# Attention and a mixture of experts for eight sequences: the last one computed with all experts

**Profile.** How to read it: one execution, slowest core, us unless ns; L and a number is a source line. 1 busy time by engine, 2 the same in 40 slices (tenths; PEclk the granted TensorE clock), 3 DMA queues, 4 the chain that set the end, 5 groups by cost and what they waited for, 6 DMA issues and landing times.

```text
span 425.8 us, 9188 instructions
## 1 busy us (share of the span) xinstructions
PE 345.7 (81%) x2832; PEld 309.8 (73%) x2832; DVE 238.5 (56%) x683; ACT 177.1 (42%) x436; POOL 228.3 (54%) x488
## 2 busy tenths in 40 slices
PE   0766868999979999899999996829999889599610
PEld 0666758899979999799997986729888667477400
DVE  3421976585764758586858793715645623145413
ACT  2553053354462543534446433303466546355300
POOL 8540277576573576868467887725620300247643
PEclk9988969899996999999999997658999989799855
DMA  7399989799491446672762012410254734468643
GB/s 229 56 153 205 162 181 124 270 137 239 82 144 33 68 91 117 113 112 75 116 94 104 14 44 85 146 49 2 91 170 126 248 125 128 129 181 275 178 142 105
DMA packets 61043, 54.76 MB, mean 129 GB/s; under 512 B 5508, under 2 KB 56836, under 8 KB 60804
## 3 DMA queue, kind: packets, MB, share of 16 engines
q1 hardware_dynamic: 57924, 45.78, 50.7%
q0 software_dynamic: 3072, 8.39, 6.3%
HBM read 31.61 MB, written 22.54 MB: 127 GB/s over the span
## 4 chain that ended last, share of the span: by engine, by line
PE 46%; POOL 19%; issue 11%; DMA 10%; DVE 7%; SPq 3%; ACT 3%; POOLq 1%; DVEq 0%; ACTq 0%
PE bank L987 13%; PE bank L891 9%; PE bank L1045 7%; POOL raw L686 6%; DMA QS<-parts_d 5%; POOL xs_d L671 4%; SPq L434 3%; PE bank L1057 3%; DMA KS<-parts_d 3%; PE bank L974 2%; PE bank L1036 2%; PE bank L956 2%; DMA raw<-ys_d,back_i 2%; PE bank L928 2%; POOL fold L638 1%
## 5 line engine op out<-in xcount | busy, mean ns | idle before, releaser
L987 PE MATMUL bank<-VB,PT 128*128 128x68 f32 x768 | 102.5, 287 | 10.8 <-issue 8.9
L987 PEld LDWEIGHTS bank<-VB,PT 128*128 128x128 f32 x768 | 97.8, 204 | 12.5 <-issue 9.0
L546 ACT ACTIVATE PT<-bank 128x384 f32<-128x384 f32 x128 | 57.6, 489 | 107.2 <-PE bank L977 92.7
L726 DVE TENSOR_REDUCE nmax<-bank 128x12 f32<-128x384 f32 x128 | 64.5, 553 | 10.6 <-PE bank L959 10.4
L686 POOL DMA_INDIRECT raw<-ys_d,back_i x32 | 30.9, 966 | 53.4 <-issue 42.6
L1045 PE MATMUL bank<-wgu_sb,xgt 128*128 x184 | 52.3, 409 | 6.0 <-issue 4.1
L638 POOL TENSOR_TENSOR fold<-oblk 128x128 f32<-128x128 f32 x64 | 29.1, 455 | 37.7 <-DVE oblk L736 34.3
L1045 PEld LDWEIGHTS bank<-wgu_sb,xgt 128*128 128x128 f32 x184 | 32.8, 199 | 14.6 <-issue 10.1
L956 PE MATMUL bank<-KS,QS 96*128 96x256 bf16 x128 | 37.2, 291 | 7.6 <-DMA KS<-parts_d 3.6
L733 DVE RECIPROCAL linv<-bank 128x24 f32<-128x24 f32 x64 | 19.5, 305 | 39.1 <-PE bank L987 39.0
L736 DVE TENSOR_TENSOR oblk<-bank,linv 128x384 f32<-128x384 f32 x64 | 35.7, 558 | 6.5 <-POOL o_sb L647 4.4
(11 more groups left out here) (143 smaller groups left out, 804.9 us busy)
## 6 DMA issues: line engine op xcount, KB each, us to landing
parts_d<-parts SPq DMA_DIRECT2D x16, 384.0 KB, 2.9
QS<-parts_d SPq DMA_DIRECT2D x48, 128.0 KB, 5.9
KS<-parts_d SPq DMA_DIRECT2D x48, 128.0 KB, 5.6
xg<-xs_d SPq DMA_DIRECT2D x46, 128.0 KB, 2.1
ys_d<-y_sb SPq DMA_DIRECT2D x46, 128.0 KB, 2.0
xs_d<-zeros SPq DMA_DIRECT2D x18, 128.0 KB, 2.0
x_all<-x SPq DMA_DIRECT2D x8, 256.0 KB, 8.8
wgu_sb<-wgu SPq DMA_DIRECT2D x8, 256.0 KB, 8.0
```

What stands on the lines that cost most here:

```text
L546: nc.scalar.activation(PT[u % NPT][:, k % 2, :], bank[BANK["B", b, k]][:, 0:SC], ACT.Exp, scale=SCALE)\
L726: nc.vector.tensor_reduce(nmax[b % 2][:, 0:NC_, k], bank[BANK["A", b, k]][:, 0:SC] .rearrange("p (c s) -> p c s", s=BS), AX.X, ALU.max, ne ...
L987: last = pe.matmul(o[:, at:at + PW], PT[u % NPT][:, n, src:src + P], v[:, t, 2 * k + n, :], start=True, stop=True)
```

**Timings so far.**

| what | value |
|---|---|
| time, median of 3 runs (lowest, highest) | 435.91 us (420.68, 838.24) |
| time of the profiled execution | 427.56 us |
| its span | 425.8 us |
| TensorE matmuls (PE) busy | 345.7 us (81%) |
| VectorE (DVE), ScalarE (ACT), GpSimd (POOL) busy | 238.5, 177.1, 228.3 us |
| mean granted clock of TensorE | 0.90 of full |
| DMA packets | 61043, of them 56836 under 2 KB |

**Reference program.**

```python
x = x + _L0_attn_ref(_layernorm(x, axis=-1), L0_attn_Wq, L0_attn_Wk, L0_attn_Wv, L0_attn_Wo)
x = x + _L0_ffn_ref(_layernorm(x, axis=-1), L0_ffn_router_gate, L0_ffn_expert_gate_up, L0_ffn_expert_down)
...
scores = jnp.einsum('bhsd,bhjkd->bhsjk', q, kb) * SCALE
...
w = jax.nn.softmax(scores.astype(jnp.float32), axis=-1)
w = w * include[None, None, :, :, None]
out = jnp.einsum('bhsjk,bhjkd->bhsd', w, vb)
norm = jnp.sum(w, axis=(-2, -1), keepdims=False)[..., None]
return out / (norm + 1e-06)
...
probs = jax.nn.softmax((hs @ router_gate.T).astype(jnp.float32), axis=-1)
topk_scores, topk_idx = jax.lax.top_k(probs, TOP_K)
topk_scores = topk_scores / jnp.sum(topk_scores, axis=-1, keepdims=True)
...
for e in range(NUM_EXPERTS):
    inter = inter + jnp.where(m, x, 0) @ expert_gate_up[e]
gate = inter[..., 0::2]
up = inter[..., 1::2]
h = (up + UP_SCALE) * jax.nn.silu(gate * GATE_SCALE)
for e in range(NUM_EXPERTS):
    out_rows = out_rows + jnp.where(m, h, 0) @ expert_down[e]
out = jnp.zeros_like(hs).at[token_slots].add(out_rows * scores_sorted[:, None])
```

**Modification.** Batch 7 isn't routed: all eight experts are computed for its 256 tokens, with the tokens as the moving side for gate and up (dg) and as the rows for down (dd), and VectorE adds each expert's result with the token's weight for it, zero for six of eight. The routed sets are batches 0 to 4 (27 tiles) and 5 and 6 (15 tiles). The expert numbers of six tiles are packed in one integer, and TensorE's queue reads 5 and 3 integers and unpacks them by shift and mask. Scatters and gathers are single units in GpSimd's list, with their index copies apart. `parts_d` is laid out so that a piece read from it for the stack holds eight heads of a dimension, 4 KB, and 9 transfers instead of 12 load a batch; batch 0 loads in halves. The order lists of all engines are new: attention of batch 7 stands among the tiles of the first set.

```diff
-GROUPS = ((0, 1, 2, 3, 4, 5), (6, 7))
+GROUPS = ((0, 1, 2, 3, 4), (5, 6))
+
+DENSE = 7
...
+PACK = 6
+WORDS = [-(-n // PACK) for n in TILES]
...
-                    for r in range(len(part_of)):
-                        src = parts_d[b, n, :, part_of[r], :].rearrange("(h d) s -> d h s", d=HD)
-                        sp.dma_start(stk[b % NSTACK][HD * r:HD * (r + 1), :, :], src).then_inc(stack_loaded[b % NSTACK], 16)
+                    arrived, some = (half_loaded[b][k], slice(k, k + 1)) if b < EARLY else (stack_loaded[b % NSTACK], slice(0, KT))
+                    src = parts_d[b, n].rearrange("t p (d a) s -> (p d) t (a s)", d=HD)[:, some, :]
+                    dst = stk[b % NSTACK][:, :, :].rearrange("r (t a) s -> r t (a s)", t=KT)[:, some, :]
+                    row = 0
+                    for first, each in runs:
+                        sp.dma_start(dst[row:row + HD * each, :, :], src[HD * first:HD * (first + each), :, :]).then_inc(arrived, 16)
+                        row += HD * each
...
-                if stage == "sc":
+                if stage == "rw":
                     pool.wait_ge(place_step, 3 * (b + 1))
                     stand_alone(pool)
                     nc.gpsimd.tensor_copy(row_i[:, b, :, :], row_f[:, b, :, :]).then_inc(row_known, 1)
                     pool.wait_ge(row_known, b + 1)
...
+                if stage == "sc":
+                    r, t = k // TT, k % TT
+                    if k == 0:
+                        pool.wait_ge(xn2_done, TT * (b + 1))
+                    nc.gpsimd.indirect_dma_start(
+                        xs_d[group_of(b)], bass.IndirectOffsetOnAxis(ap=row_i[:, b, r, t:t + 1], axis=0),
+                        xn2[b % 2][:, t, :], None).then_inc(scattered[b % 2], 16)
...
+                if stage == "da":
+                    src = bank[BANK["dg", b, k]]
...
+                    nc.vector.scalar_tensor_tensor(out=dgs[k % 2], in0=dth[k % 2], scalar=1.0, in1=src[:, 0:S],
+                                                   op0=ALU.add, op1=ALU.mult).then_inc(dgs_done, 1)
...
+                    nc.vector.scalar_tensor_tensor(out=dhid[k % 2], in0=src[:, S:2 * S], scalar=0.5, in1=dgs[k % 2],
+                                                   op0=ALU.mult, op1=ALU.mult).then_inc(drained["dg"], 1)
+                if stage == "dc":
...
+                    for t in range(TT):
+                        last = nc.vector.scalar_tensor_tensor(out=x_all[:, b, t, :], in0=bank[BANK["dd", b, k]][:, H * t:H * (t + 1)],
+                                                              scalar=weight[:, t, k:k + 1], in1=x_all[:, b, t, :],
+                                                              op0=ALU.mult, op1=ALU.add).then_inc(added, 1)
...
+                if stage == "dg":
...
+                    for a in range(2):
+                        for kt in range(KT):
+                            last = pe.matmul(dst[:, S * a:S * (a + 1)], wgu_sb[:, k, kt, NI * a:NI * (a + 1)], x2t[:, kt, :],
+                                             start=kt == 0, stop=kt == KT - 1)
+                    last.then_inc(ready["dg"], 1)
+                if stage == "dd":
+                    pe.wait_ge(drained["dg"], k + 1)
+                    for t in range(TT):
+                        last = pe.matmul(dst[:, H * t:H * (t + 1)], dhid[k % 2][:, P * t:P * (t + 1)], wdn_sb[:, k, :],
+                                         start=True, stop=True)
+                    last.then_inc(ready["dd"], 1)
                 if stage == "tr":
-                    pe.wait_ge(tab_known, b + 1)
-                    regs = expert_regs[0:TILES[b]]
-                    pe.load(regs, tab_i[b][0:1, 1, 0:TILES[b]])
-                    experts = {n: pe.snap(r, min_val=0, max_val=NE - 1) for n, r in enumerate(regs)}
+                    if k == 0:
+                        pe.wait_ge(pack_known, b + 1)
+                    pe.load(pack_regs[b][k:k + 1], pack_i[b][0:1, k:k + 1])
+                    word = pe.snap(pack_regs[b][k], min_val=0, max_val=16 ** PACK - 1)
+                    for n in range(PACK * k, min(PACK * (k + 1), TILES[b])):
+                        experts[b, n] = pe.snap((word >> (4 * (n % PACK))) & 7, min_val=0, max_val=NE - 1)
```

More of the change, by code:

```diff
@@ L34 @@
 NPART = 3
+Q_RUNS = [(0, 3), (0, 2), (0, 1)]
+K_RUNS = [(part, 1) for part in K_PART]
+N_RUNS = len(Q_RUNS) + len(K_RUNS)
 DOT_ROWS = len(Q_PART) * HD
@@ L42 @@
 NSTACK = 3
+EARLY = 1
 NPT = 3
-GROUPS = ((0, 1, 2, 3, 4, 5), (6, 7))
+GROUPS = ((0, 1, 2, 3, 4), (5, 6))
+DENSE = 7
 TOP = 2
@@ L53 @@
 STRIDE = MOST * S + P
-MAXT = max(TILES)
+PACK = 6
+WORDS = [-(-n // PACK) for n in TILES]
+MAXW = max(WORDS)
+MAXT = MAXW * PACK
+ROWS_AT_ONCE = 8
 FIRST_TILE = [sum(TILES[:n]) for n in range(len(GROUPS))]
@@ L66 @@
 C_ROW = C_TILE + MAXT
-CONSTS = C_ROW + MAXT
+C_PACK = C_ROW + MAXT
+CONSTS = C_PACK + PACK
 NTAB = 5
 SP_ORDER = (
[8 rows of a table removed]
[8 rows of a table added]
 )
 ACT_ORDER = (
[18 rows of a table removed]
[17 rows of a table added]
 )
 POOL_ORDER = (
[5 rows of a table removed]
[6 rows of a table added]
 )
 DVE_ORDER = (
[11 rows of a table removed]
[12 rows of a table added]
 )
 PE_ORDER = (
[42 rows of a table removed]
[43 rows of a table added]
 )
@@ L195, in wait, with whole_loads @@
         eng.wait_ge(sem, value)
+def whole_loads(b):
+    return len([n for n in range(b + 1) if n % NSTACK == b % NSTACK and n >= EARLY])
 def tile_number(g, k):
@@ L202, in group_of @@
 def group_of(b):
-    return next(g for g, members in enumerate(GROUPS) if b in members)
+    return next((g for g, members in enumerate(GROUPS) if b in members), None)
 COUNTED = [len([n for n in range(b) if n != GROUPS[group_of(n)][-1]]) for b in range(NB)]
-NTABSTEP = 14
+NTABSTEP = 16
 def preln_block_attention_moe(nc, x, wqkv, wo, wr, wgu, wdn, consts, tables, blocks, out, parts_d, max_d, xs_d, ys_d):
@@ L239, in preln_block_attention_moe @@
         tile_no = cst[:, C_TILE:C_ROW]
-        tile_row = cst[:, C_ROW:CONSTS]
+        tile_row = cst[:, C_ROW:C_PACK]
+        shifted = cst[:, C_PACK:CONSTS]
         tables_b = sb("tables_b", [P, NTAB, P], BF16)
@@ L309, in preln_block_attention_moe @@
         tab_f = sb("tab_f", [P, 2, MAXT], F32)
-        tab_i = [sb(f"tab_i{g}", [P, 2, MAXT], I32) for g in range(len(GROUPS))]
+        tab_i = [sb(f"tab_i{g}", [P, MAXT], I32) for g in range(len(GROUPS))]
+        weighed = sb("weighed", [P, MAXW, PACK], F32)
+        pack_f = sb("pack_f", [P, MAXW], F32)
+        pack_i = [sb(f"pack_i{g}", [P, MAXW], I32) for g in range(len(GROUPS))]
         start = sb("start", [P, NE], F32)
@@ L324, in preln_block_attention_moe @@
         y_sb = [sb(f"y_sb{n}", [P, H], F32) for n in range(NY)]
+        dth, dgs, dhid = ([PT[n][:, :, :].rearrange("p a s -> p (a s)")[:, S * a:S * (a + 1)] for n in range(2)]
+                          for a in range(3))
+        share = sb("share", [P, TOP, TT, NE], F32)
+        weight = sb("weight", [P, TT, NE], F32)
         bank = [pb(f"bank{n}") for n in range(8)]
-        ready = {s: sem(f"{s}_ready") for s in ("xT", "q", "k", "v", "mT", "oT", "wo", "x2T", "rt", "cu", "tx", "tg", "tT", "td")}
-        drained = {s: sem(f"{s}_drained") for s in ("xT", "v", "mT", "oT", "x2T", "rt", "cu", "tx", "tg", "tT", "td")}
+        ready = {s: sem(f"{s}_ready") for s in ("xT", "q", "k", "v", "mT", "oT", "wo", "x2T", "rt", "cu", "tx", "tg", "tT", "td", "dg", "dd")}
+        drained = {s: sem(f"{s}_drained") for s in ("xT", "v", "mT", "oT", "x2T", "rt", "cu", "tx", "tg", "tT", "td", "dg")}
         consts_loaded, tables_loaded, blocks_loaded = sem("consts_loaded"), sem("tables_loaded"), sem("blocks_loaded")
@@ L345, in preln_block_attention_moe @@
         stack_loaded = [sem(f"stack_loaded{n}") for n in range(NSTACK)]
+        half_loaded = [[sem(f"half_loaded{b}{n}") for n in range(2)] for b in range(EARLY)]
         a_ready, a_max = sem("a_ready"), sem("a_max")
@@ L356, in preln_block_attention_moe @@
         scattered = [sem(f"scattered{n}") for n in range(2)]
-        zrow_known, tab_step, tab_known, back_step, back_known = (sem(s) for s in (
-            "zrow_known", "tab_step", "tab_known", "back_step", "back_known"))
+        zrow_known, tab_step, tab_known, pack_known, back_step, back_known = (sem(s) for s in (
+            "zrow_known", "tab_step", "tab_known", "pack_known", "back_step", "back_known"))
+        dtanh_done, dgs_done, weight_step, added = sem("dtanh_done"), sem("dgs_done"), sem("weight_step"), sem("added")
         tails_cleared = [sem(f"tails_cleared{g}") for g in range(len(GROUPS))]
@@ L388, in _ @@
             zero_regs = [ctx.enter_context(sp.register(f"zero_row{e}")) for e in range(NE)]
-            row_regs = [ctx.enter_context(sp.register(f"tile_row{n}")) for n in range(MAXT)]
+            row_regs = [ctx.enter_context(sp.register(f"tile_row{n}")) for n in range(sum(TILES))]
             rows = {}
@@ L422, in _ @@
                     stand_alone(sp)
```

(162 more changed lines are left out.)

**Outcome.** Faster: a run takes 8.1% less time than it did.

The changed kernel took 394.21 us in the median of 10 runs (389.08 to 469.44), the kernel before 428.51 us (420.68 to 838.24). The ratio is 0.919, 95% interval 0.912 to 0.926. The profiled execution of the changed kernel took 389.74 us with a span of 387.9 us, 37.9 us less than the 425.8 us before; the medians differ by 34.3 us.

A forecast was written before the change was run, and what follows sets the result against it. TensorE was taken as the bound until 406.3 us: 406.3 + 13 - 9 - 6 - 4 = 400 us, plus a tail of about 4 us, span 404 us; forecast 403 us, 8 times in 10 between 392 and 417 us.

The forecast's parts named there:

- The tail: After TensorE's last product: gathers and additions run under the dense batch, leaving about 4 us instead of 19.5 us.
- The dense batch's work: On TensorE: eight experts at 2.6 us add 20.6 us, four tiles fall away (7.3 us), 13 us more work.
- The expert numbers: TensorE's two stretches of reading them, 8.9 and 4.1 us: 9 us saved, as 31 and 15 reads become 5 and 3.
- The stack loads: TensorE's early idle time of 28 us: loads from 1 KB and smaller pieces become short, saving 6 us.
- Batch 7's attention among the tiles: TensorE's waits among the tiles: attention of batch 7 spread there fills another 4 us of them.
- The rival: On TensorE: unpacking costs what reads cost, waits and lower clock add 10 us; about 430 us, no separate chance given.
- the first term: TensorE's reads of expert numbers, 8.9 and 4.1 us: 9 us counted as saved; in the opposing case nothing comes back.

**Why the prediction was right, and where it missed.**

The forecast was 403 us (392 to 417), faster with a chance of 0.86. The median was 394.21 us and the ratio 0.919, so the direction and the range held, the range by 2 us. The gain was larger than forecast and came in good part from other terms than those of the sum, so that the time fell within the range is partly luck: one saving was counted that didn't come, two were counted too small.

**Main cause.** Of 37.9 us of span, 15.5 us are the shorter tail and 22.4 us the earlier end of TensorE. The tail alone is nearly worth nothing: with only the dense batch added, the kernel before went from 428 to 426 us (ratio 0.995), since TensorE ended 12.2 us later. What made the kernel faster is that TensorE waits less and holds its full clock, by the 4 KB pieces and by the rest of the change (the new order of the lists and what was changed with it) together. With the pieces alone the ratio was 0.968. With the dense batch, the packed numbers and the pieces in the old order it was 0.952, so the rest adds about 14 us to reach 0.919. With the pieces taken back out of the changed kernel it was 0.977. Up to TensorE's end the mean granted clock rose from 0.92 to 0.98 and its idle time fell from 60.6 to 40.4 us.

**The tail.** Forecast: about 4 us instead of 19.5, as gathers and additions run under the dense batch. Measured: 4.0 us, in the changed kernel and with the dense batch alone. Right.

**The dense batch's work.** Forecast: 20.6 us added, 7.3 us taken off, 13 us net. Measured: 2.6 us for an expert in the trace, 20.9 us for eight, and 12.2 us later for TensorE with this part alone. Right.

**The expert numbers.** Forecast: 9 us saved of the 8.9 and 4.1 us in which TensorE read them. This step failed. With the packing alone, both waits vanished and 1.7 us in nine small pieces were left of them, but TensorE ended only 2.7 us sooner, and the time was the same (ratio 0.9986, 0.993 to 1.004). At the same place TensorE then waited 3.0 us for VectorE, and its other waits grew, so its idle time fell by 5.4 us and not by 11.3; its busy time rose by 2.8 us, as the stretches at half clock were still there; and behind TensorE the gathers still took 20.2 us. A wait that ends last hides the next one close behind it. What the packing is worth within the new order wasn't measured.

**The stack loads.** Forecast: 6 us, since loads from small pieces (512 bytes each) become short. The mechanism was right and the size was half: with this part alone TensorE ended 10.7 us sooner and the ratio was 0.968, some 14 us. The sum counted the waits (6.3 us for the stack) and left out the matmuls at half clock behind them: of the 10.7 us, 7.9 are less idle time and 2.8 less busy time for the same matmuls, and between 120 and 160 us TensorE did 367 matmul records before against 422. The loads also became fewer, 9 for a batch instead of 12, and what each of the two brings wasn't separated.

**Batch 7's attention among the tiles.** Forecast: 4 us. All that the change holds besides the dense batch, the packing and the pieces brings about 14 us. This term too was too small, or stood for other things: from 240 to 280 us, around the first tile, the clock is 0.80 in the kernel before and 0.91 in the changed one. How much of the 14 us is batch 7's place, and how much the first set of five batches, the early loads or the single scatters and gathers, stays open. A kernel with batch 7's attention put ahead of the tiles took 419 us, but it brought waits of its own and was slower than the old order with the same three parts.

**The rival.** The way to 430 us was that unpacking costs TensorE's queue what the reads cost, while batch 7's attention and the dense products run with waits at a lower clock. Neither happened: 1.7 us of queue time stood in place of 13.0, and the clock rose. Its outcome for the first term, that nothing of the 9 us comes back, was nearly true of the packing alone, by another way.

On the clock, the traces show two levels, 1.0 and 0.5 of 2.4 GHz, and mixtures of them where a stretch spans both. Most of the falls shown here stand behind waits of TensorE. The Trainium skill ("TensorE: Matmul & The Clock Gate", Part 1) tells of these two states, with the slow one as the default and activity as what releases it. By that page, filling waits pays twice, and the traces agree in sum: 20.2 us less idle time came with an estimated 15.8 us less of busy time for the same work. They don't show that each fall needs a wait: with the 4 KB pieces alone the clock was at 0.70 and 0.62 between 230 and 240 us, with no wait above 0.3 us since 205 us.

**What to carry to other kernels.**

Price a wait of TensorE with the stretch behind it: count the matmuls in equal stretches of the profile and read the clock, since the half-clock time after a wait can exceed the wait. A wait that ends last is worth only the distance to the next one, so take it out alone before counting on it. Work moved under a tail pays little if it lengthens the bounding engine by the same amount; cheaper transfers and a better-fed order were worth more here.

**What the runs showed of the hardware.**

Half clock can last long after small waits. With batch 7's attention ahead of the tiles, TensorE waited 2.7, 1.5 and 1.2 us between 255 and 275 us, and then stood at half clock from about 275 to 300 us, while the profile shows it busy for 5.00 of every 5 us up to 295. How long it lasts isn't set by the wait alone: after a wait of 2.4 us for a load at 125 us the kernel before was back at full clock by 135 us, and the one with the dense batch alone, after a wait of 2.0 us at the same place, only after 140 us (0.50, 0.50 and 0.68 in the three stretches of 5 us from 130 us on).

Reading 512-byte pieces took the DMA engines 30 us more in all than 4 KB pieces for the same 45.78 MB, although the stores of the parts were cut from 1.5 KB to 512-byte pieces in the same step. The number of transfers fell with it, from 12 to 9 for a batch.
